# TensorE's loop over the turns of the layer phase, written out over two turns

## The chip, the cores and the metric

One core of one Trainium2 chip. The metric is the device time of one execution in microseconds; lower is better.

## The reference

The input is x, 2 x 2048 tokens of 128 channels in fp32. It is normalised (xn), and two branches start from xn:

```python
x = L0_attn_hidden_states
xn = _layernorm(x, axis=-1)
s = mamba(xn, ...)                  # d_inner 256, 16 states
g = silu(layers(xn, ...))           # six layers
x = x + s * g

for i in range(DEPTH):              # in layers(), DEPTH = 6
    x = attn_layer(shift_tokens(x), Wqkv[i], q_scale[i], k_scale[i], Wo[i]) + x
    x = ffn_layer(shift_tokens(x), ln_g[i], ln_b[i], W1[i], b1[i], W2[i], b2[i]) + x
```

attn_layer is local attention with 16 heads of 64 channels and windows of 32 tokens: each window sees itself and the one before. Queries and keys are normalised to length one, scaled and rotated; then come scores, softmax, the weighted values and the projection Wo. ffn_layer is a LayerNorm, a gated hidden layer of 341 channels (GELU) and an output product.

## The kernel before, in words

The program has four phases: phase_norm, phase_mamba, phase_layers and phase_join. Each engine has its own instruction stream, and they meet through semaphores alone. The change lies in phase_layers, which takes the span from about 1100 us to 4730 us.

phase_layers works in turns. A turn takes 256 tokens of both batches through one layer, so a layer has 8 turns (NT) and six layers have 48 (TURNS). In a turn there are four units (UNITS), s = 0 to 3: a batch and half of the heads. On TensorE a unit consists of

- qk (L788): four groups of four matmuls that make queries and keys, each group into a bank of the ring in PSUM;
- norm_k (L799) and norm_q (L808): sums of squares, 16 and 8 matmuls;
- scores (L819, L825): two matmuls that put the mask into ps_s, and 128 small ones of 64 x 64, one after another with no wait between them;
- turn (L848): eight transposes of the softmax into ps_p, behind one wait for p_normed;
- weigh (L861): 64 matmuls of the turned softmax with the values.

The scores of a unit come one segment later than its qk, turn and weigh two segments later. Beside these stand value (L837), project (L872), average (L884), hidden (L894) and hidden_out (L905), some of which belong to the turn before or the one before that (LAG). The order in body(it) is written out by hand and is the same in each full turn. So each turn has scores four times: at s = 0 for the last unit of the turn before ("first scores"), at s = 1, 2 and 3 for units 0, 1 and 2 ("second", "third", "fourth scores"). Behind the first scores come turn, hidden and norm_k; behind the second turn and norm_k; behind the third turn and project; behind the fourth turn and average.

Between the engines a unit runs so: TensorE's product, ScalarE's squares (L967), VectorE's rotation out of the bank (L1194, which frees it), a transfer that swaps halves (L697), GpSimd's sum (L1115), scores on TensorE, VectorE's scaling and maximum, GpSimd's scaling (L1125), ScalarE's exponential (L996), VectorE's sum (L1239), GpSimd's normalisation (L1133), the transposes on TensorE, ScalarE's copies (L1013, L1020). At the start of a layer (turns 8, 16, ... 40) SyncE loads the weights wqk and parq anew and TensorE waits for them ahead of its first qk.

body(it) is called for it = 0 to AHEAD with a plain number, which writes these turns out in the program, with AHEAD = 2: turns 0, 1 and 2. The loop's own instructions, its COMPARE_BRANCH among them, have line L953. Two partial turns are written out behind it. ScalarE, VectorE and GpSimd have loops of the same form over the same turns, SyncE one inside another; the change leaves them as they are.

Of the kernel before, what the change touches and what calls it, by code (L numbers as in the profile page):

```python
# [57 lines left out]
def wait_alone(eng, sem, value, spare):  # L58

    eng.wait_ge(sem, value)
    eng.sem_inc(spare, 1)  # L62
# [444 lines left out]
TURNS = DEPTH * NT  # L507
AHEAD = max(LAG.values())
# [7 lines left out]
def has_turn(it, lag):  # L516

    return not isinstance(it, int) or lag <= it < TURNS + lag

def has(it, k):

    return not isinstance(it, int) or 0 <= it * UNITS + k < TURNS * UNITS
# [29 lines left out]
def phase_layers(nc, xt, d):  # L553
# [8 lines left out]
    with ExitStack() as ctx:  # L562
# [216 lines left out]
        def _(pe):  # L779
            def qk(it, s, kq, g):  # L780

                b, o = unit(s)
                job = ("qk"[kq] + str(g), s)
                if s % 2 + kq + g == 0:
                    pe.wait_ge(xin_ready, it * 4 + 2 * b + 2)
                wait_free(pe, it, job)
                for c in range(2):
                    last = nc.tensor.matmul(ps_of(job)[:, TILE * c:TILE * (c + 1)], wqk[:, kq, 4 * o + 2 * g + c, :], xin[:, b, :],  # L788
                                            start=True, stop=True)
                last.then_inc(full[bank_of(job)], 1)  # L790

            def norm_k(it, k):

                job = ("nk", k)
                wait_free(pe, it, job)
                pe.wait_ge(squared, (it * UNITS + k) * 4 + 4)
                for half in range(2):
                    for c in range(4):
                        last = nc.tensor.matmul(ps_of(job)[32 * c:32 * c + 32, TILE * half:TILE * (half + 1)], ones_half[:, half, :],  # L799
                                                sqs[:, 1, c, :], start=True, stop=True)  # L800
                last.then_inc(full[bank_of(job)], 1)
# [9 lines left out]
            def scores(it, k):  # L811

                n = it * UNITS + k
                i = (it + (NT - 1 if k < 0 else 0)) % NT
                wait_from(pe, sm_step, n * 4 - 2)
                pe.wait_ge(added[0], n + 1)
                wait_alone(pe, added[1], n + 1, spare["pe"])
                for half in range(2):
                    nc.tensor.matmul(ps_s[:, half, :], ident_b[:], mask[:, bass.ds((i + NT - 1) // NT * MASKW, MASKW)], start=True, stop=False,  # L819
                                     skip_group_check=True)  # L820
                for w in range(NWIN):
                    for c in range(4):
                        for half in range(2):
                            r = slice(64 * half, 64 * half + 64)
                            last = nc.tensor.matmul(ps_s[32 * c:32 * c + 32, half, 64 * pos(w):64 * pos(w) + 64],  # L825
                                                    qr[r, k % 2, c, WIN * w:WIN * (w + 1)],
                                                    kr[r, k % UNITS, c, WIN * w:WIN * (w + 2)], start=False, stop=True,
                                                    skip_group_check=True)
                last.then_inc(scores_done, 1)
# [11 lines left out]
            def turn(it, s):  # L841
                n = it * UNITS + s

                pe.wait_ge(p_normed, n + 1)
                wait_from(pe, ot_ready, n)
                for half in range(2):
                    for k in range(4):
                        last = nc.tensor.transpose(ps_p[:, half, P * k:P * (k + 1)], pr[:, s % 2, half, P * k:P * (k + 1)], ident[:])  # L848
                last.then_inc(turned, 1)
# [16 lines left out]
            def project(t, b):  # L866
                job = (f"wo{b}", None)
                wait_free(pe, t, job)
                pe.wait_ge(ot_ready, t * UNITS + 2 * b + 2)
                for o in range(2):  # L870
                    for c in range(4):
                        last = nc.tensor.matmul(ps_of(job)[:, 0:TILE], wo[:, 4 * o + c, :], ot[:, b, o, c, :],  # L872
                                                start=(o + c == 0), stop=(o + c == 4))
                last.then_inc(full[bank_of(job)], 1)

            def average(t, name):

                job = (name, None)
                wait_free(pe, t, job)
                if name == "mean":  # L880
                    pe.wait_ge(ff_dve, t * 4 + 2)
                else:
                    pe.wait_ge(ff_act, t * 2 + 1)
                nc.tensor.matmul(ps_of(job), mean_w[:], xf[:] if name == "mean" else xsq[:],  # L884
                                 start=True, stop=True).then_inc(full[bank_of(job)], 1)

            def hidden(t, c):
                job = (f"h{c}", None)
                wait_free(pe, t, job)
                if c == 0:  # L890
                    pe.wait_ge(ff_dve, t * 4 + 4)
                m = P if c < 2 else FFR
                for part in range(2):
                    last = nc.tensor.matmul(ring[0:m, bank_of(job) + part, :], w1[:, FF * part + P * c:FF * part + P * c + m],  # L894
                                            xn[:], start=True, stop=True)
                last.then_inc(full[bank_of(job)], 1)

            def hidden_out(t):
                job = ("out", None)
                wait_free(pe, t, job)  # L900
                wait_taken(pe, t, ("h1", None))
                wait_taken(pe, t, ("h2", None))
                for c in range(3):
                    m = P if c < 2 else FFR
                    last = nc.tensor.matmul(ps_of(job), w2[0:m, c, :], gate[0:m, c, :], start=(c == 0), stop=(c == 2))  # L905
                last.then_inc(full[bank_of(job)], 1)

            def body(it):
                if has_turn(it, 0):
                    wait_alone(pe, wqk_in, 32 * (it // NT) + 32, spare["pe"])  # L910
                for s in range(UNITS):
                    if has(it, s):
                        qk(it, s, 0, 0)
                        qk(it, s, 0, 1)
                    if s == 0 and has_turn(it, 2):
                        wait_alone(pe, wf_in, 48 * ((it - 2) // NT) + 48, spare["pe"])
                        hidden(it - 2, 0)
                    if s == 1 and has_turn(it, 2):
                        hidden_out(it - 2)
                    if has(it, s):  # L920
                        qk(it, s, 1, 0)
                        qk(it, s, 1, 1)
                    if has(it, s - 1):
                        scores(it, s - 1)
                    if has(it, s - 2):
                        turn(it, s - 2)
                    if s == 0 and has_turn(it, 2):
                        hidden(it - 2, 1)
                        hidden(it - 2, 2)
                    if s == 2 and has_turn(it, 1):  # L930
                        project(it - 1, 1)
                    if s == 3 and has_turn(it, 1):
                        average(it - 1, "var")
                    if has(it, s):
                        norm_k(it, s)
                        norm_q(it, s)
                    if has(it, s - 2):
                        weigh(it, s - 2)
                    if s == 0 and has_turn(it, 1):
                        wait_alone(pe, wo_in, 16 * ((it - 1) // NT) + 16, spare["pe"])  # L940
                        project(it - 1, 0)
                    if s == 2 and has_turn(it, 1):
                        average(it - 1, "mean")
                    if s in (1, 3) and has(it, s):
                        if s == 1:
                            wait_alone(pe, wv_in, 16 * (it // NT) + 16, spare["pe"])
                        value(it, s // 2)

            pe.wait_ge(consts, 16 * NCONST)
            pe.wait_ge(cleared, 5)  # L950
            for it in range(AHEAD + 1):
                body(it)
            with pe.Fori(AHEAD + 1, TURNS) as it:  # L953
                body(it)
            for it in range(TURNS, TURNS + AHEAD):
                body(it)

# [580 lines left out]
```

## Time and profile before

| | us |
|---|---|
| runs of the kernel before | 4760.04, 4810.10, 4814.46 |
| their median | 4810.1 |
| the profiled execution, its own time | 4760.48 |
| its span, first to last instruction | 4758.7 |
| TensorE busy in it | 3837.3 |
| VectorE busy | 3461.1 |
| ScalarE busy | 2559.0 |
| GpSimd busy | 2204.5 |

PE stands for TensorE's matmuls, PEld for its weight loads (which overlap them), PEldq for instructions of its sequencer, DVE for VectorE, ACT for ScalarE, POOL for GpSimd, SP for SyncE. Times in rows are us from the span's start. L788 is line 788 of the kernel.

### The profile page before, as it was taken

The numbers are of one execution on the slowest core, as the hardware profiler recorded it, in microseconds if no ns is written. First come the engines' busy times: TensorE is split into PE (matmuls) and PEld (weight loads), VectorE is DVE, ScalarE is ACT, GpSimd is POOL, SyncE is SP. The second block draws the span as 40 slices with busy tenths as digits, with TensorE's granted clock in tenths as the row PEclk, the third lists the DMA queues.
The fourth block names the chain that finished last, engine by engine and source line by source line (L and its number), as shares of the span: only waits on it lengthen the run. The fifth ranks groups of instructions, "written<-read, shape, count | busy, mean of one in ns | idle before, by whom it ended". The sixth has DMA issues, their size and how long they took to land. (4 is left out here: it accounts for less than half of the span.)

```text
span 4758.7 us, 129714 instructions
## 1 busy us (share of the span) xinstructions
PE 3837.3 (81%) x50656; PEld 2421.7 (51%) x50848; DVE 3461.1 (73%) x4510; ACT 2559.0 (54%) x3985; POOL 2204.5 (46%) x2059
## 2 busy tenths in 40 slices
PE   3556656656999888988889898888988889898886
PEld 1112222214666566666566665666656666566664
DVE  5777787876877767777677776777767777677774
ACT  2333333334666656666566665666656666566663
POOL 1232333334555545555455554455545555455552
PEclk7677777778999999999999999999999999999998
DMA  1000000004434444443444334434443444443433
GB/s 32 2 3 2 2 2 2 1 2 107 116 95 100 98 105 108 98 98 94 111 102 103 95 94 107 102 97 102 97 111 94 102 98 100 107 102 94 98 94 91
DMA packets 121855, 376.82 MB, mean 79 GB/s; under 512 B 35176, under 2 KB 40944, under 8 KB 111184
## 3 DMA queue, kind: packets, MB, share of 16 engines
q1 hardware_dynamic: 121360, 368.87, 31.6%
q8 instruction: 475, 7.78, 0.7%
q14 instruction: 20, 0.16, 0.0%
HBM read 50.11 MB, written 4.19 MB: 11 GB/s over the span
## 5 line engine op out<-in xcount | busy, mean ns | idle before, releaser
L1125 POOL TENSOR_TENSOR pr<-pr,qinv 128x512 f32<-128x512 f32 x384 | 418.1, 1109 | 1393.9 <-DVE pr L1232 1393.9
L788 PE MATMUL ring<-xin,wqk 128*128 128x256 f32 x3072 | 753.8, 393 | 172.8 <-issue 89.2
L788 PEld LDWEIGHTS ring<-xin,wqk 128*128 128x128 f32 x3072 | 588.2, 195 | 398.9 <-issue 247.0
L393 POOL TENSOR_TENSOR dBu<-dtx,bsp 128x1024 f32<-128x1024 f32 x128 | 323.4, 2529 | 751.7 <-DVE dtx L453 433.8
L967 ACT ACTIVATE sqs<-ring 128x512 f32<-128x512 f32 x768 | 441.5, 593 | 354.8 <-PE ring L788 353.1
L1013 ACT COPY prt<-ps_p 64x1024 f32<-64x1024 f32 x384 | 386.5, 1007 | 379.5 <-PE ps_p L848 377.3
L296 PE MATMUL ps_y<-hc,m_ident 128*128 128x512 f32 x512 | 376.0, 875 | 243.0 <-DVE hc L468 243.0
L1194 DVE SCALAR_TENSOR_TENSOR sines<-ring,parq,tabs 128x512 f32<-128x512 f32 x768 | 570.0, 742 | 0.0
L1239 DVE TENSOR_REDUCE ssum<-pr 128x16 f32<-128x1024 f32 x192 | 234.3, 1220 | 401.7 <-ACT pr L996 399.6
L461 DVE TENSOR_TENSOR_SCAN hs<-dA,state,dBu 128x512 f32<-128x512 f32 x256 | 508.2, 2025 | 21.2 <-POOL dBu L393 21.2
L1115 POOL TENSOR_TENSOR qr<-qr,moved 128x512 f32<-128x512 f32 x384 | 492.1, 1303 | 3.5 <-DMA moved<-sines 3.5
L1115 POOL TENSOR_TENSOR kr<-kr,moved 128x512 f32<-128x512 f32 x384 | 488.2, 1293 | 4.8 <-DMA moved<-sines 4.7
L861 PEld LDWEIGHTS ps_p<-prt,vals 128*64 128x64 f32 x12288 | 377.0, 138 | 120.6 <-issue 120.6
L1194 DVE SCALAR_TENSOR_TENSOR qr<-ring,parq,tabs 128x512 f32<-128x512 f32 x384 | 286.8, 747 | 207.5 <-ACT sqs L967 198.0
L861 PE MATMUL ps_p<-prt,vals 128*64 128x64 f32 x12288 | 402.3, 224 | 39.2 <-issue 39.2
L1133 POOL TENSOR_TENSOR pr<-pr,sinv 128x512 f32<-128x512 f32 x384 | 393.1, 1047 | 61.6 <-DVE sinv L1241 61.5
L837 PE MATMUL ring<-wv,xin 128*128 128x512 f32 x768 | 368.2, 612 | 57.5 <-DVE q_turned L1204 57.2
L872 PE MATMUL ring<-ot,wo 128*128 128x256 f32 x1536 | 395.8, 416 | 1.2 <-ACT ot L1020 1.2
L1194 DVE SCALAR_TENSOR_TENSOR kr<-ring,parq,tabs 128x512 f32<-128x512 f32 x384 | 286.3, 746 | 95.6 <-POOL kinv L1108 48.3
L872 PEld LDWEIGHTS ring<-ot,wo 128*128 128x128 f32 x1536 | 314.7, 210 | 52.6 <-issue 1.4
L1020 ACT COPY ot<-ps_p 128x1024 f32<-128x1024 f32 x192 | 194.3, 1012 | 259.2 <-PE ps_p L861 259.2
L296 PEld LDWEIGHTS ps_y<-hc,m_ident 128*128 128x128 f32 x512 | 122.1, 264 | 410.6 <-DVE hc L468 248.2
(130 smaller groups left out, 6339.5 us busy)
## 6 DMA issues: line engine op xcount, KB each, us to landing
moved<-sines SPq DMA_DIRECT2D x1536, 128.0 KB, 2.4
vals<-vals SPq DMA_DIRECT2D x96, 768.0 KB
tabs<-in_tables SPq DMA_DIRECT2D x49, 512.0 KB, 3.5
vals<-vals SPq DMA_DIRECT2D x96, 128.0 KB
vals<-vhalo SPq DMA_DIRECT2D x96, 128.0 KB
vhalo<-vals SPq DMA_DIRECT2D x95, 128.0 KB, 3.2
wqk<-in_wqk SPq DMA_DIRECT2D x6, 1024.0 KB, 4.8
wv<-in_wv SPq DMA_DIRECT2D x6, 512.0 KB, 4.5
```

The source lines that it names most:

```text
L296: last = nc.tensor.matmul(ps_y[:, h, :], ident[:], hc[:, n % 2, h, :], start=(n == 0), stop=(n == STATE - 1))
L461: i = nc.vector.tensor_tensor_scan(hs[:, n % 2, h, :], dA[:, n % 2, h, :], dBu[:, n % 2, h, :], state[:, n, h:h + 1], ALU.mult, ALU.add)
L788: last = nc.tensor.matmul(ps_of(job)[:, TILE * c:TILE * (c + 1)], wqk[:, kq, 4 * o + 2 * g + c, :], xin[:, b, :], start=True, stop=True)
L837: last = nc.tensor.matmul(ring[:, bank_of(job) + n, :], xin[:, b, P * i:P * (i + 1)], wv[:, 512 * n:512 * (n + 1)], start=True, stop=True)
L861: last = nc.tensor.matmul(ps_p[64 * half:64 * half + 64, c // 2, at:at + 2 * WIN], vals[:, k, DH * head:DH * (head + 1)], prt[:, half, k, ...
L872: last = nc.tensor.matmul(ps_of(job)[:, 0:TILE], wo[:, 4 * o + c, :], ot[:, b, o, c, :], start=(o + c == 0), stop=(o + c == 4))
L967: nc.scalar.activation(sqs[:, kq, 2 * g:2 * g + 2, :], ps_of(job), ACT.Square).then_inc(squared, 1)
L1013: last = nc.scalar.copy(prt[r, :, :, :, lower].rearrange("p h k c q -> p (h k c) q"), ps_p[r].rearrange("p h (m q) -> p (h m) q", q=WIN))
L1115: last = nc.gpsimd.tensor_tensor(v, v, moved[:, kq, c:c + 2], ALU.add)
L1125: nc.gpsimd.tensor_tensor(v, v, factor.unsqueeze(2).broadcast_to([P, NWIN, 2 * WIN]), ALU.mult).then_inc(q_scaled, 1)
L1133: last = nc.gpsimd.tensor_tensor(v, v, factor.unsqueeze(2).broadcast_to([P, NWIN, 2 * WIN]), ALU.mult)
L1194: t = nc.vector.scalar_tensor_tensor(out=out, in0=ps_of(job).rearrange("p (c t) -> p c t", c=2), scalar=parq[:, kq:kq + 1], in1=tabs[:, ba ...
```

## The change

The number of turns written out ahead of TensorE's loop goes from three to four, and the loop's body holds two turns: it runs for two = 2 to 23 and calls body for turns 2 x two and 2 x two + 1, that is for turns 4 to 47. The work, its order and its waits stay.

```diff
--- before.py
+++ after.py
@@ -948,10 +948,11 @@
 
             pe.wait_ge(consts, 16 * NCONST)
             pe.wait_ge(cleared, 5)
-            for it in range(AHEAD + 1):
-                body(it)
-            with pe.Fori(AHEAD + 1, TURNS) as it:
-                body(it)
+            for it in range(AHEAD + 2):
+                body(it)
+            with pe.Fori((AHEAD + 2) // 2, TURNS // 2) as two:
+                body(two * 2)
+                body(two * 2 + 1)
             for it in range(TURNS, TURNS + AHEAD):
                 body(it)
 
```

## Rows read from the trace of the kernel before

**Rows 1.** The page's part 1: busy us, share of the span, instructions

```profile
PE 3837.3 (81%) x50656; PEld 2421.7 (51%) x50848; DVE 3461.1 (73%) x4510; ACT 2559.0 (54%) x3985; POOL 2204.5 (46%) x2059
```

**Rows 2.** Stretches: us, PE, PEld, DVE, ACT, POOL busy (x), PEclk, DMA, GB/s

```profile
1255.10:1323.40 68.30, 64.88 (x1051) 44.69 (x1048) 54.47 (x80) 46.04 (x72) 39.12 (x40) 1.00 0.44 106
1323.40:4627.30 3303.90, 2918.20 (x45515) 2015.20 (x45686) 2406.16 (x3477) 2022.05 (x3168) 1715.93 (x1760) 0.97 0.41 100
```

**Rows 3.** PE's groups by line: busy us, mean ns, idle before us, what ended it

```profile
L788 PE MATMUL ring<-xin,wqk 128*128 128x256 f32 x3072 | 753.8, 393 | 172.8 <-issue 89.2 <-DMA parq<-in_parq 58.8 <-DVE xin L1166 13.1
...
L848 PE MATMUL ps_p<-l_ident,pr 128*128 128x128 f32 x1536 | 230.6, 285 | 120.4 <-issue 112.5 <-POOL pr L1133 7.4
```

**Rows 4.** Line L953, TensorE's sequencer: duration ns min/median/max, first and last start

```profile
L953 PEldq COMPARE_BRANCH  x45: 83/3482/3945, 1364.3 to 4668.1; - x45
```

**Rows 5.** PE in order of time around a jump: start us, us

```profile
1961.28 1.98 PE L837 MATMUL ring<-wv,xin 128*128 128x512 f32 x4 [0.73 <-DVE q_turned L1204]
1965.33 1.99 PE L788 MATMUL ring<-xin,wqk 128*128 128x256 f32 x8 [2.07 <-issue]
```

**Rows 6.** PE in order of time, third scores of a loop turn

```profile
2153.46 1.59 PE L825 MATMUL ps_s<-kr,qr 64*32 64x64 f32 x128
2154.98 0.77 PE L848 MATMUL ps_p<-l_ident,pr 128*128 128x128 f32 x5
2158.58 0.55 PE L848 MATMUL ps_p<-l_ident,pr 128*128 128x128 f32 x3 [2.83 <-issue]
2158.97 5.30 PE L872 MATMUL ring<-ot,wo 128*128 128x256 f32 x16
```

**Rows 7.** The same view: third and fourth scores of turn 2, first of turn 3

```profile
1269.18 1.60 PE L825 MATMUL ps_s<-kr,qr 64*32 64x64 f32 x128
...
1284.83 1.48 PE L825 MATMUL ps_s<-kr,qr 64*32 64x64 f32 x128
...
1302.98 1.65 PE L825 MATMUL ps_s<-kr,qr 64*32 64x64 f32 x128
```

**Rows 8.** DMA queue of instructions: packets, MB; 2111.7 to 2186.3, then 1228.8 to 1294.1

```profile
q8 instruction: 10, 0.16, 1.0%
...
q8 instruction: 8, 0.13, 0.9%
```

**Rows 9.** PE in order of time, fourth scores of a loop turn

```profile
2245.91 1.44 PE L825 MATMUL ps_s<-kr,qr 64*32 64x64 f32 x122
2248.16 0.31 PE L825 MATMUL ps_s<-kr,qr 64*32 64x64 f32 x6 [0.81 <-issue]
```

**Rows 10.** PEld in order of time, right behind scores in turn 0

```profile
1124.94 0.79 PEld L799 LDWEIGHTS ring<-sqs,ones_half 128*32 128x32 f32 x16 [2.40 <-issue]
```

**Rows 11.** PE: first scores of turn 4; fourth of 46, first of 47

```profile
1374.73 1.76 PE L825 MATMUL ps_s<-kr,qr 64*32 64x64 f32 x128
...
4585.94 1.49 PE L825 MATMUL ps_s<-kr,qr 64*32 64x64 f32 x128
...
4606.74 1.76 PE L825 MATMUL ps_s<-kr,qr 64*32 64x64 f32 x128
```

**Rows 12.** PE: third and fourth scores of turns 3 and 47

```profile
1337.41 1.55 PE L825 MATMUL ps_s<-kr,qr 64*32 64x64 f32 x128
...
1354.01 1.44 PE L825 MATMUL ps_s<-kr,qr 64*32 64x64 f32 x122
...
4641.27 1.55 PE L825 MATMUL ps_s<-kr,qr 64*32 64x64 f32 x128
...
4657.62 1.43 PE L825 MATMUL ps_s<-kr,qr 64*32 64x64 f32 x122
```

**Rows 13.** Stretches behind and ahead of the stall of rows 6, columns as rows 2

```profile
2160.10:2163.30 3.20, 3.20 (x10) 2.59 (x9) 0.90 (x1) 1.08 (x2) 2.13 (x3) 0.55 0.74 169
2145.95:2149.40 3.45, 3.45 (x11) 1.62 (x9) 0.00 (x0) 2.37 (x3) 3.45 (x4) 1.00 0.00 0
```

**Rows 14.** Line L68, TensorE's sequencer, 2111.7 to 2186.3, columns as rows 4

```profile
L68 PEldq ALU_OP  x29: 32/32/36, 2120.1 to 2182.7; - x29
```

## The prediction

> **What bounds the kernel now.** I read the page's busy shares first, then the stretches of the layer phase, then TensorE's own rows in order of time. TensorE has the largest share of the whole program, 81% [rows 1]. The work falls into turns, and two kinds can be compared: turn 2, written out in the program, and the 44 turns behind it, in which TensorE runs its loop. Turn 2 took 68.30 us, from just behind the start of its second scores to the same place a turn later, with TensorE busy for 64.88 of them (95%). The 44 later turns took 3303.90 us, 75.09 each, with TensorE busy 66.3 and VectorE 54.7 [rows 2]. So the same work takes 6.8 us longer in the loop, VectorE's load is the same (54.5 in turn 2), and TensorE idles 8.8 us a turn in place of 3.4. TensorE is the bound, and what it loses in the loop is where a change to that loop can pay: 44 x 6.8 = 299 us in all.
>
> The idle time has two main places. One is the head of the turn: L788 waited 89.2 us for "issue", which is nothing that another engine did, and L848, the transposes of the softmax, 112.5 us [rows 3]. For the first the cause is plain. The jump back at L953 takes 3482 ns by the median, and 83 ns the one time that it isn't taken [rows 4]. TensorE has some work queued, so the array stands still for about 2.1 us of it [rows 5]. For the second no jump is near. In a loop turn the array stops for 2.83 us after five of eight transposes, in the middle of one group that has a single wait in front, just behind the third of the turn's four scores [rows 6]. In turn 2 the distance from third to fourth scores shows nothing of the kind: 1269.18 to 1284.83, 15.65 us [rows 7].
>
> **Where the second stall comes from.** Instructions arrive by a queue of their own, in packets: ten of 0.16 MB together in one loop turn, eight of 0.13 MB in turn 2 [rows 8], 16 KB each. A loop turn has 1038 loads, as many matmuls and 74 register, semaphore and branch instructions, 2150 in all, so it is fetched anew in every turn and a packet holds about 256 instructions (2150 in some 8.4 packets, and two fetches more for the jump and what was read ahead). The stalls without a wait lie on that grid: the one behind the third scores comes at load 677 of the turn, and a smaller one, in 5 turns of 45, at load 926, inside the fourth scores after 122 of 128 matmuls [rows 9]. Between them are 249 loads, 249 matmuls and 14 others: 512, twice 256. Scores are 256 instructions that run in 1.5 us, so a packet that holds little else is used up before the next is there. I take this for the cause: third scores fill one packet nearly exactly (they begin 11 instructions ahead of its start). In the turns written out one scores group lies exactly on a packet, in turn 0, and a gap of 2.40 us follows it [rows 10], in which a wait for a bank may have its part; all those of turns 1 and 2 lie across two packets and show none.
>
> The page "Runtime: NRT & Kernel Launch" of the Trainium skill, section "Instruction fetch mechanics", says that crossing such a border is mostly hidden; the 2.83 us above say that here, behind scores, it is not. By that rule the second stall would have another cause and would stay, which is the first rival below.
>
> **The change part by part.**
> 1. *Jumps.* The loop now starts at turn 4 and jumps back ahead of turns 6, 8, ... 46: 21 jumps for 44. Layer starts are turns 8, 16, ... 40, all at a jump that stays; there TensorE waits for weights (58.8 us in 5 waits [rows 3]) and the jump is hidden in both kernels. Of the 39 jumps that show, 23 go and 16 stay. Price: from fourth scores of a turn to first scores of the next it is 18.15 us without a jump (1284.83 to 1302.98 [rows 7]); over the 39 turns with a visible one the mean is 21.07, the first 20.72 (from 1354.01) and the last 20.80 [rows 11, 12]. Over the 23 that go, the excess over 18.15 sums to 69 us (3.0 each, the clock losses in it included). The shortest of the 39 is 20.3 and the longest 22.2, so the bounds are 2.15 and 4.05 us each, 49 to 93 us in all.
> 2. *Place of the code.* The loop now begins one written-out turn later. Such a turn is 1038 loads, 1038 matmuls and 37 waits, 2113 instructions, which is 8 x 256 + 65. So in the first turn of the body everything moves by 65 against the packets, in the second by 65 + 2150 = 167 modulo 256. Counted on from load 677, which starts a packet, the four scores of a loop turn now begin at 189, 241, 245 and 12 of theirs; in the first turn 254, 50, 54 and 77, in the second 100, 152, 156 and 179. The third scores leave their packet in both turns. Price: from third to fourth scores the mean over 45 turns is 18.06 us (first 16.60, last 16.35 [rows 12]), against 15.65; 2.41 x 45 = 108 us. That the mean is above both rows is the clock: in 24 turns the granted clock falls behind the stall (0.55 in the stretch 2160.10 to 2163.30, most of it at 1.2 GHz, ahead of the stall 1.00 [rows 13]), and 16 matmuls at L872 take 5.30 us [rows 6].
> 3. *A new full packet.* In the first turn of the body the first scores begin at 254, all but exactly on a packet. That is 22 turns. Nothing of before shows its cost there. The low bound is 0: second and fourth scores, at 241 and 12, stall in few turns, and where a stall is 2 us without a clock loss the stretch grows by only 0.7 to 1.0 (16.35 to 16.60 for 15.65). The high bound is what the third scores cost, 2.41 x 22 = 53 us. I take 0.8 each, 18 us, since no large transfer of values is under way at that place, as it is at the third scores.
> 4. *Registers.* Wait values now come from 2 x two and 2 x two + 1. One L68 group has 29 such instructions a turn already, of 32 ns each [rows 14]. If each turn gets three or four more and they are about 0.1 us apart, mostly behind queued matmuls, that costs 0.1 us a turn, 5 us in all; low bound 0, the high one is the last rival.
> 5. Every other engine keeps its loop and its waits; the semaphores count as before. What is late next, with the stalls gone, is what turn 2 shows: waits of 0.2 to 0.8 us for VectorE and GpSimd.
>
> Sum: 69 + 108 - 18 - 5 = 154 us. The profiled execution took 4760.5 us (span 4758.7), so 4606. The runs shown are 4760.0, 4810.1 (the median) and 4814.5, and the profiled one agrees with the lowest. If in the two others the clock falls in the 21 remaining turns too, at some 2.5 us each, that is an estimated 52 us, just their distance, and it goes with the stall. So I don't add those 50 us to the forecast, but a few, and put it at **4615 us**, 4.1% under the median.
>
> **The rivals.**
> - *Only the jumps pay.* The stall at L848 has a cause other than the packets' borders, or the borders move otherwise than I count, so that it stays in nearly all turns. For: I infer the grid from a handful of places. Against: 512 instructions between two of them, and none in turns 1 and 2. Time: 4760 - 69 to 4810 - 69, 4691 to 4741, say 4725: 1.8% under the median.
> - *The gain is swallowed.* TensorE runs ahead, but VectorE and GpSimd can't keep 68 us a turn for long, and waits grow elsewhere. Turn 2 speaks against it, but it is one turn. A branch that costs about 108 ns, as "Advanced Engine Details and Errata" of the Trainium skill (section "Control Flow Timing") has it, would give the same picture: 23 of them are 2.5 us. The 3482 ns of L953 contradict it for this loop. Time: the mean of the runs shown, 4795, no change.
> - *Slower.* The register work grows by more than half. In the stretch ahead of each scores TensorE's sequencer is not ahead of the array, since it must itself wait there, and each added instruction shows at about 0.1 us. It decides from 154 / 44 = 3.5 us a turn, 35 instructions more on the present 74, all exposed. Doubled (74 more, 7.4 us a turn) it gives 4760 + 326 - 159 = 4927. With turns of full packets twice as frequent as I count it would need fewer.
>
> **How the numbers follow.** Forecast 0.66, only the jumps 0.17, swallowed 0.11, slower 0.06. A measurement of this kernel can tell about 2% from no change. Of the forecast's cases nearly all are faster by more than that; of "only the jumps" about a third is. Faster 0.71, same 0.24, slower 0.05. The low end is 4760.5 - 93 - 108 = 4560, nothing lost for the new packet; the high end reaches into "only the jumps": 4740.
>
> **What would show it.** In the profile after: L953's branch 22 times, each still over 3 us; L788 "issue" idle near 37 us in 16 waits; L848 "issue" idle down from 112.5 to under 50 us, and where it stays, behind first scores and every second turn. Some 18.5 packets of instructions in two turns. A mean clock in the loop above 0.97, and a second turn of each pair near 68.5 us, the first near 71.5 to 72.5. The prediction is wrong if L848 behind the third scores still idles 2 us in every turn, if the pair's two turns are alike, or if waits for VectorE at L837 and L788 grow by what the stalls lose.

## The result, and the profile after

| | before | after |
|---|---|---|
| median of four runs each, us | 4791.0 | 4654.9 |
| lowest and highest | 4760.0, 4814.5 | 4653.5, 4658.2 |
| profiled execution, its own time | 4760.5 | 4654.2 |
| span | 4758.7 | 4652.4 |

The ratio is 0.9721, with a 95% interval of 0.9653 to 0.9789: 2.8% faster. The runs of after also lie closer together, within 5 us where before had 54. The spread of before has gone with the stall behind the third scores, as the prediction's sum assumed; the experiments below agree, with 54 us again where the stall stays (256 fillers) and 17 us where the code is only moved (161).

Page of the kernel after, parts 1 and 3 (busy us, share, instructions; then the queue of instructions: packets, MB, share):

```profile
PE 3801.5 (82%) x50848; PEld 2383.4 (51%) x50848; DVE 3499.2 (75%) x4510; ACT 2559.6 (55%) x3985; POOL 2208.0 (47%) x2059
...
q8 instruction: 451, 7.39, 0.7%
```

TensorE has 36 us less to do than in [rows 1], although the work is the same: in the loop it spends 82 us at its lower clock where it had spent 181. VectorE has 38 us more to do, and its work is the same too. That second number was not expected and turns out to matter.

TensorE's groups by line, after (columns as in [rows 3]):

```profile
L788 PE MATMUL ring<-xin,wqk 128*128 128x256 f32 x3072 | 747.7, 391 | 135.0 <-DMA parq<-in_parq 59.4 <-issue 36.8 <-DVE sines L1195 20.8
...
L837 PE MATMUL ring<-wv,xin 128*128 128x512 f32 x768 | 368.5, 613 | 57.8 <-DVE q_turned L1205 57.6
L872 PE MATMUL ring<-ot,wo 128*128 128x256 f32 x1536 | 352.6, 383 | 2.1 <-ACT ot L1021 1.2 <-issue 0.9
L825 PE MATMUL ps_s<-kr,qr 64*32 64x64 f32 x24576 | 306.3, 226 | 22.1 <-issue 22.1
...
L848 PE MATMUL ps_p<-l_ident,pr 128*128 128x128 f32 x1536 | 213.8, 280 | 47.8 <-POOL pr L1134 28.9 <-issue 18.9
```

Against [rows 3], "issue" at L788 falls from 89.2 to 36.8 us, and at L848 from 112.5 to 18.9. The branch (columns as in [rows 4]) runs 22 times, and a taken one is no cheaper than it was:

```profile
L953 PEldq COMPARE_BRANCH  x22: 83/3394/3934, 1503.0 to 4568.7; - x22
```

The same 44 turns as in [rows 2], again from just behind second scores to the same place, and the packets of one pair of turns in the view of DMA queues (stretch 2076.0 to 2219.5):

```profile
1321.00:4528.00 3207.00, 2884.90 (x45673) 1978.43 (x45672) 2443.13 (x3477) 2022.55 (x3169) 1719.83 (x1760) 0.99 0.43 103
```

```profile
q8 instruction: 19, 0.31, 0.9%
```

3303.9 us have become 3207.0, 97 less. The rest of the 106 us of span lies outside the loop: 2 us ahead of it, and some 7 behind, where the written-out end had a stall of its own in before and has none now.

To see where the 97 us lie, I took the start of every scores group from the trace. The table has the mean distance in us, over turns 3 to 47 before and 4 to 46 after. "Even" turns come first in the loop's body, "odd" ones second, with the jump at their end.

| | before, all | after, even | after, odd |
|---|---|---|---|
| second to third scores | 14.58 | 15.43 | 14.42 |
| third to fourth | 18.06 | 15.67 | 15.58 |
| fourth to first of the next turn, no layer start | 21.07 | 19.65, no jump | 21.57, jump |
| the same, layer start | 32.11 | | 32.62 |
| first to second | 20.07 | 20.96 (ahead of even) | 20.08 (ahead of odd) |

Summed over the 44 turns: third to fourth scores -109 us. The 23 turns that lost their jump -35. The 16 visible jumps that stay +9.5, layer starts +2.5, first to second scores +20, second to third +15. That makes the measured -97.

The two +20 and +15 are new stalls. TensorE in order of time, after, first turn of a pair (columns: start us, us, line, tiles, count, idle time ahead):

```profile
1514.79 1.60 PE L825 MATMUL ps_s<-kr,qr 64*32 64x64 f32 x128
1516.36 0.33 PE L848 MATMUL ps_p<-l_ident,pr 128*128 128x128 f32 x1
1517.68 0.93 PE L848 MATMUL ps_p<-l_ident,pr 128*128 128x128 f32 x7 [0.99 <-issue]
...
1535.93 1.28 PE L825 MATMUL ps_s<-kr,qr 64*32 64x64 f32 x104
1538.24 0.43 PE L825 MATMUL ps_s<-kr,qr 64*32 64x64 f32 x24 [1.03 <-issue]
1538.60 1.09 PE L848 MATMUL ps_p<-l_ident,pr 128*128 128x128 f32 x8
...
1551.38 1.58 PE L825 MATMUL ps_s<-kr,qr 64*32 64x64 f32 x128
1552.89 1.09 PE L848 MATMUL ps_p<-l_ident,pr 128*128 128x128 f32 x8
1553.82 3.62 PE L872 MATMUL ring<-ot,wo 128*128 128x256 f32 x16
```

The last three lines stand where [rows 6] had 2.83 us of idle time and then 5.30 us for L872. Both are gone. The first scores now have a stall one transpose behind them (expected; in 16 of 22 turns over 0.45 us, 1.2 us each by the weight loads). The second scores have one inside them, after 104 of 128 matmuls (not expected; in all 22 turns, 1.2 us). Both groups end with a packet: by a count of TensorE's instructions they begin at 252 and 48 of theirs, so they use up 256 and 208 instructions in 1.5 us from there.

### The profile page after: what moved, and what is told of

Its sections match the earlier page's. It is cut to its first block and busy times, and to the rows that moved or that the text cites. A ratio compares the mean times of both kernels' runs of the same rounds, so it can differ in the third digit from the quotient of the medians.

```text
span 4652.4 us, 129712 instructions
## 1 busy us (share of the span) xinstructions
PE 3801.5 (82%) x50848; PEld 2383.4 (51%) x50848; DVE 3499.2 (75%) x4510; ACT 2559.6 (55%) x3985; POOL 2208.0 (47%) x2059
## 5 line engine op out<-in xcount | busy, mean ns | idle before, releaser
L1126 POOL TENSOR_TENSOR pr<-pr,qinv 128x512 f32<-128x512 f32 x384 | 422.1, 1120 | 1347.0 <-DVE pr L1233 1347.0
L788 PE MATMUL ring<-xin,wqk 128*128 128x256 f32 x3072 | 747.7, 391 | 135.0 <-DMA parq<-in_parq 59.4
L788 PEld LDWEIGHTS ring<-xin,wqk 128*128 128x128 f32 x3072 | 583.0, 194 | 363.4 <-issue 198.4
L837 PE MATMUL ring<-wv,xin 128*128 128x512 f32 x768 | 368.5, 613 | 57.8 <-DVE q_turned L1205 57.6
L872 PE MATMUL ring<-ot,wo 128*128 128x256 f32 x1536 | 352.6, 383 | 2.1 <-ACT ot L1021 1.2
L825 PEld LDWEIGHTS ps_s<-kr,qr 64*32 64x32 f32 x24576 | 270.2, 105 | 108.7 <-issue 107.4
```

The costliest lines, as they stand in the source:

```text
L837: last = nc.tensor.matmul(ring[:, bank_of(job) + n, :], xin[:, b, P * i:P * (i + 1)], wv[:, 512 * n:512 * (n + 1)], start=True, stop=True)
L1126: nc.gpsimd.tensor_tensor(v, v, factor.unsqueeze(2).broadcast_to([P, NWIN, 2 * WIN]), ALU.mult).then_inc(q_scaled, 1)
```

## Why a turn without a jump still isn't a turn 2

Turn 2 took 18.15 us from fourth to first scores. The even turns of after take 19.65, without a jump and without a stall. All engines in order of time, after, end of turn 4:

```profile
1429.87 2.49 POOL L1126 TENSOR_TENSOR pr<-pr,qinv 128x512 f32<-128x512 f32 x2 [5.40 <-DVE pr L1233]
1429.88 1.58 DVE L1279 SCALAR_TENSOR_TENSOR xsq<-xf,par,l_rstd 128x512 f32<-128x512 f32 x1 [0.17 <-issue]
...
1431.50 1.15 DVE L1282 TENSOR_SCALAR xn<-xsq,par 128x512 f32<-128x512 f32 x1
...
1432.57 0.44 DVE L1205 STREAM_TRANSPOSE q_turned<-ring 128x256 f32<-128x256 f32 x1
...
1433.14 1.98 PE L837 MATMUL ring<-wv,xin 128*128 128x512 f32 x4 [1.29 <-DVE q_turned L1205]
1433.14 2.06 DVE L1167 COPY xin<-xt 64x256 f32 x2
...
1435.33 1.59 PEld L788 LDWEIGHTS ring<-xin,wqk 128*128 128x128 f32 x8 [1.04 <-issue]
1435.33 1.99 PE L788 MATMUL ring<-xin,wqk 128*128 128x256 f32 x8 [0.22 <-DVE xin L1167]
```

Columns are as above, with the engine named. Read it backwards. TensorE's next turn needs xin, which VectorE copies at L1167. VectorE gets there only after the FFN's normalisation (L1279, L1282) and q_turned (L1205). That chain sets the end here, and TensorE waits on it twice, 1.29 and 0.22 us. The first of the two waits is no product of the change. It stood in the page of before, in this row:

```profile
L837 PE MATMUL ring<-wv,xin 128*128 128x512 f32 x768 | 368.2, 612 | 57.5 <-DVE q_turned L1204 57.2
```

57 us over 46 turns are 1.2 us a turn, in before as in after, and turn 2 had none of it. So turn 2 was a turn that VectorE entered with work in hand. And the chain has grown. VectorE's line of the normalisation (duration ns min/median/max), before, then after:

```profile
L1278 DVE SCALAR_TENSOR_TENSOR xsq<-xf,par,l_rstd x48: 743/747/1516, 1224.3 to 4714.5; 128x512 f32<-128x512 f32 x48
```

```profile
L1279 DVE SCALAR_TENSOR_TENSOR xsq<-xf,par,l_rstd x48: 744/1590/1601, 1222.4 to 4608.2; 128x512 f32<-128x512 f32 x48
```

It is the same instruction, and it takes 747 ns before and 1590 after, in 43 of 48 turns. Those 43 x 0.84 us are 36 us, nearly all of the 38 us by which VectorE grows in the page. In the rows above it begins 10 ns behind GpSimd's L1126. In turn 2 of the same kernel it began 0.16 us ahead of it (1289.73 and 1289.89), and near the jump of [rows 5] 0.25 us ahead (1958.86 and 1959.11 in the trace of before); both times it took 0.75 us. The two go together in the traces of all kernels of this document: L1279 (in some of them L1278 or L1280) takes over 1.2 us 442 times, each time with an instruction of GpSimd's that had begun or begins at most 15 ns behind it, and 0.75 us wherever GpSimd's begins 50 ns behind it or later, or none runs. No run moved the one against the other and left all else as it was, so that is a tie and not yet a cause.

## The experiments

Each is compared with the kernel before on its own chip. "In the loop" is the time of the 44 turns, 3303.9 us before and 3207.0 after. For a kernel with another number of turns written out it is the same 44 turns.

**Move the code, change nothing else.** 161 instructions that only raise a spare semaphore stand ahead of the layer phase in the kernel before.

```diff
+            for _ in range(161):
+                pe.sem_inc(spare["pe"], 1)
             pe.wait_ge(consts, 16 * NCONST)
```

> The kernel before with one turn per jump, and 161 instructions that only count a spare semaphore put ahead of TensorE's first wait of the layer phase. All work, all waits and all 44 jumps stay; only the place of TensorE's code against the packets of 256 instructions moves, so that no scores fill a packet (they begin at 94, 146, 150 and 173). If the place makes the stall behind the third scores: the distance from third to fourth scores falls from 18.06 to 15.6 us in every turn, no issue gap at L848, the jumps keep their 3.4 us, and the time is 80 to 108 us under the kernel before, about 4690. If the stall has another cause (data traffic, or the jump): third to fourth scores stays near 18 us and the time within 10 us of the kernel before.

4679.4 us, ratio 0.9775 (0.9702 to 0.9848). In the loop it took 3205.4 us: all that the changed kernel gains there, with all 44 jumps in place. The total is 126 us under before's median of 4804.9 on that chip, where 80 to 108 were expected. Third to fourth scores fell to 15.6 us, and L848's "issue" from 112.5 us to:

```profile
L848 PE MATMUL ps_p<-l_ident,pr 128*128 128x128 f32 x1536 | 210.6, 280 | 38.2 <-POOL pr L1135 33.1 <-issue 5.1
```

The loop begins 24 us later than in before, which is why the total is that much over the changed kernel's. Of these, 16 us are the instructions: they take 24.7 us (0.15 us each), of which the first 9 or so lie beside a wait that before has too. The other 8 us arise in turns 0 to 2, whose scores now lie at other places as well (third to fourth scores of turn 2: 17.40 us for 15.65). The stall is a matter of place.

**The control: a whole packet of them.** 256 in place of 161, so that every instruction of the loop keeps its place in its packet.

> Control: the kernel before with 256 such instructions at the same place, one packet in full, so that the code's place against the packets is what it was. If only the place matters: third to fourth scores 18.06 us as before, the same gaps at the same instructions, and the time within 15 us of the kernel before (the instructions themselves lie under the wait for constants). If the added instructions help or hurt by themselves, or delay TensorE at the start so that the phases of data traffic shift: a change of more than 20 us.

4836.6 us, ratio 1.0077 (1.0034 to 1.0121): 32 us over before's median, where at most 15 were expected. In the loop 3302.2 us, 2 less than before, with the gaps at the same instructions. The rest is the fillers' price at the start, where the first product of the layer phase begins 28 us later. So the fillers by themselves do nothing for the loop:

```profile
L848 PE MATMUL ps_p<-l_ident,pr 128*128 128x128 f32 x1536 | 231.6, 285 | 122.2 <-issue 114.5 <-POOL pr L1135 6.5
```

**Move the changed kernel's code.** 55 of them in the changed kernel, meant to take first scores off the packet's end.

> The changed kernel with 55 such instructions ahead of the layer phase, so that the scores of the first turn of the body begin at 51, 103, 107 and 130 and those of the second at 153, 203, 207 and 230 of their packets. If the stalls that are left in the first turn (behind its first scores at 252, inside its second at 48) come from the place: they go, first to second scores falls from 21.1 to 20.0 and second to third from 15.5 to 14.4 us there, and the time is 22 x 2.2 = 48 us under the changed kernel, about 4607. The fourth scores at 230 may stall in a few turns. If those stalls are made by the jump ahead of them: no change against the changed kernel, 4655. Against the one-turn loop with 161 such instructions it has 23 visible jumps fewer and else no stalls in either: the difference of the two is the price of the jumps alone, 23 x 2.9 = 67 us if a jump costs what it did between fourth and first scores, under 35 if the other engines take half of it back.

4706.0 us, ratio 0.9832 (0.9760 to 0.9904), 51 us worse than the changed kernel: a miss, and a useful one. The stalls at the scores mostly went (second to third 14.43 us in both turns). But the target of the jump now lay six instructions ahead of a packet's border (four of the sequencer, a weight load and its matmul). TensorE in order of time around a jump of this kernel:

```profile
1954.75 1.98 PE L837 MATMUL ring<-wv,xin 128*128 128x512 f32 x4 [1.29 <-DVE q_turned L1207]
1958.78 0.48 PE L788 MATMUL ring<-xin,wqk 128*128 128x256 f32 x1 [2.06 <-issue]
1961.75 3.35 PE L788 MATMUL ring<-xin,wqk 128*128 128x256 f32 x7 [2.49 <-issue]
```

One matmul, and then a second wait of 2.49 us (behind all 16 visible jumps, 2.25 to 5.84 us by the weight loads, 3.7 by the mean). Then the next matmuls run at the lower clock, with 0.50 granted from 1961.7 to 1965.2: 3.35 us for seven. Fourth to first scores took 26.28 us with the jump. The instruction queue's packets lie as far apart: one starts at 1955.8, behind the branch (1954.9), and the next at 1958.9 only. The target's place matters as much as that of a dense group.

**One turn per jump, at a good place.** The kernel before with five turns written out ahead of the loop in place of three, and nothing else.

```diff
-            for it in range(AHEAD + 1):
+            for it in range(AHEAD + 3):
                 body(it)
-            with pe.Fori(AHEAD + 1, TURNS) as it:
+            with pe.Fori(AHEAD + 3, TURNS) as it:
```

> The kernel before with five turns written out in place of three, and the loop of one turn per jump from turn 5: 42 jumps in place of 44, of which 37 are visible. Its scores begin at 63, 115, 119 and 142 of their packets, and nothing is added. If the place of the code gives the gain: no stall behind any scores, fourth to first scores 21.5 us with each jump as in the run with 161 added instructions, 73.2 us from second scores of turn 3 over 44 turns less two jumps (3205 less 4 us), and 4650 to 4660 us in all, the time of the changed kernel, which has half the jumps. If halving the jumps gave the changed kernel's gain: near 4790.

4654.4 us, ratio 0.9700 (0.9643 to 0.9757), 3206.3 in the loop. This equals the changed kernel, with 42 jumps in place of 21. The halved number of jumps, the point of the change by its name, brings nothing that a better place doesn't bring: 22 x (0.9 + 1.0) us of new stalls in the body of two turns eat up 23 x 1.9 us of jumps.

**All turns written out.** No loop and no jump; each turn then lies 65 instructions further on than the one before.

```diff
-            for it in range(AHEAD + 1):
-                body(it)
-            with pe.Fori(AHEAD + 1, TURNS) as it:
-                body(it)
-            for it in range(TURNS, TURNS + AHEAD):
+            for it in range(TURNS + AHEAD):
                 body(it)
```

> The kernel before with all 48 turns written out on TensorE: no loop and no jump at all, 102,000 instructions. A written-out turn is 2113 instructions, so each turn lies 65 further on against the packets, and the four scores pass through all places. If scores that fill a packet stall and others don't: issue gaps behind or inside scores in about one turn of four, where scores begin between about 235 and 52, and none in the others; a turn without one takes 69.7 us, set by VectorE, and not 68.3 as turn 2 did; 4590 to 4610 us in all. If the stalls come with jumps or with data traffic at set places of the turn: either none, and 4575 us, or at the third scores of every turn, and near 4680.

4631.4 us, ratio 0.9658 (0.9601 to 0.9715), 3170.7 in the loop: 20 to 40 us short of what I expected. It gives a map of the stall, since the third scores pass through all places of a packet:

| third scores begin at | turns | with a stall | gap, us |
|---|---|---|---|
| 0 to 53 | 10 | 8 | 3.3 to 4.9 |
| 57 to 216 | 29 | 0 | |
| 220 to 252 | 9 | 9 | 0.6 to 3.3 |

In each of the 17 the gap lies on the border of a packet, to within an instruction or two. One of them, with TensorE in order of time:

```profile
1696.20 0.38 PE L819 MATMUL ps_s<-mask,ident_b 128*128 128x512 bf16 x1 [0.19 <-issue]
1696.51 1.46 PE L825 MATMUL ps_s<-kr,qr 64*32 64x64 f32 x113
1701.50 0.47 PE L825 MATMUL ps_s<-kr,qr 64*32 64x64 f32 x15 [3.54 <-issue]
```

Second and first scores stall at 243 to 255 and 0 to 15 only, for 0.5 to 1.6 us. The kernel also settles the floor. With no jump at all, fourth to first scores took 19.33 us, and not turn 2's 18.15.

**A smaller transfer.** Why is the third scores' stall the largest? The spread of the values (L703, 768 KB) runs about then. Here it moves 64 of 1024 columns. This kernel leaves that part of the values out (GpSimd first sets their tile to zero, and the engines wait for that too), so its result is not the reference's.

```diff
-                sp.dma_start(vals[WIN:, 0:2, :], vals[0:P - WIN, 2:4, :]).then_inc(vals_in, 16)
+                sp.dma_start(vals[WIN:, 0:2, 0:DH], vals[0:P - WIN, 2:4, 0:DH]).then_inc(vals_in, 16)
```

> The kernel before, with code, jumps and places as they were, but the large transfer that spreads the values (L703, 768 KB twice a turn) moves 64 of its 1024 columns: the values of 15 of 16 heads aren't spread for most keys, and zeros or old values stand there. With all turns written out, third scores lost 3.3 to 4.9 us at bad places and first, second and fourth 0.7 to 1.6. If the difference is that the instruction packet waits among this transfer, which is under way at the third scores only: the gap behind the third scores falls from 2.57 us to 1 us or less, third to fourth scores from 18.06 to below 16.3, in-loop time by 80 us or more, about 4700 in all. If the third scores are slow to be fed for another reason (their order in the turn, the other engines): third to fourth scores stays above 17.5 and the time within 30 us of the kernel before.

4677.7 us, ratio 0.9792 (0.9750 to 0.9834); 3230.2 in the loop, 74 less than before for 80 or more expected. With the code at the same place, the gap behind the third scores fell from 2.57 to 0.88 us by the weight loads, and third to fourth from 18.06 to 15.64 us. TensorE in order of time:

```profile
2141.10 0.77 PE L848 MATMUL ps_p<-l_ident,pr 128*128 128x128 f32 x5 [0.21 <-POOL pr L1133]
2142.93 0.55 PE L848 MATMUL ps_p<-l_ident,pr 128*128 128x128 f32 x3 [1.07 <-issue]
...
2155.25 1.43 PE L825 MATMUL ps_s<-kr,qr 64*32 64x64 f32 x122
2158.03 0.31 PE L825 MATMUL ps_s<-kr,qr 64*32 64x64 f32 x6 [1.34 <-issue]
```

The instruction queue's own packets, in the traces of before and of this kernel, show why. In before, the next packet starts 2.11 us after the third scores enter theirs (mean of turns 4 to 46), with all 16 DMA engines busy until then. It takes 1.21 us, and the weight loads go on 1.43 us behind its end. With the small transfer it starts after 0.62 us, and the other two times are 1.04 and 1.38. So the stall has two causes that are both needed for its size: a dense group at the end of a packet, and a large transfer that makes the next packet late. The fourth scores, though, now stall in 21 turns for 1.95 us (7 turns and 0.73 before), and fourth to first took 22.2 us. I can't say why.

**Take VectorE's chain off the path.** In the changed kernel, VectorE makes q_turned ahead of the FFN's normalisation.

```diff
+                    if has(it, s):
+                        turn_norm(it, s)
                     if s == 3 and has_turn(it, 1):
                         normed(it - 1)
-                    if has(it, s):
-                        turn_norm(it, s)
```

> The changed kernel with two steps of VectorE's body exchanged in the last segment: turn_norm (the transpose out of the bank that value's second half waits for) now ahead of normed. Theory: with TensorE's stalls gone VectorE is late at L837 (57.6 us in 46 waits), since its normed step (L1279) takes 1.59 us in place of 0.75 when GpSimd's scaling starts beside it, and stands ahead of the transpose. Then the exchange takes up to 1.2 us from each turn's fourth to first scores (19.65 to about 18.4), the wait at L837 nearly vanishes, and the time falls by 25 to 50 us. Rival: the wait moves to the next thing that VectorE has to do (shift_in for L788, the rotation of the next unit), since VectorE is the bound in that stretch as a whole: the wait at L837 goes but one of the same size comes at L788, and the time stays within 15 us.

4620.8 us, ratio 0.9648 (0.9577 to 0.9718), 34 us under the changed kernel. Turns without a jump stayed at 19.65; turns with one fell from 21.57 to 19.65 too. TensorE's groups say what happened:

```profile
L788 PE MATMUL ring<-xin,wqk 128*128 128x256 f32 x3072 | 745.2, 389 | 172.6 <-DVE xin L1167 87.0 <-DMA parq<-in_parq 58.7 <-DVE sines L1195 26.9
L837 PE MATMUL ring<-wv,xin 128*128 128x512 f32 x768 | 355.8, 606 | 0.0
```

L837 no longer waits, so TensorE reaches its branch earlier, and the 3.4 us of the jump lie beside the wait for xin. "Issue" has left the row of L788: the jump is free, and VectorE's copy sets the end in every turn. The time is in the range expected, but not for the reason given: the wait moved to xin, as the rival had it (87.0 us, 17.9 in the changed kernel), and the gain came from the jumps.

**The same on the kernel with one turn per jump**, then also with the copy of xin moved ahead of the normalisation.

> As the kernel with five turns written out and a jump in each turn, and VectorE's turn_norm ahead of normed as in the run with these two exchanged. There, fourth to first scores fell to 19.65 us in turns with a jump too. If a jump costs only what TensorE is later than VectorE at the head of the turn: every turn takes 69.7 us, jump or not, 3125 to 3135 us over the 44 turns, and 4575 to 4585 us in all, 70 to 80 under the changed kernel, with 37 visible jumps of 3.4 us each. If a jump costs its own idle time in any case: 21.5 us stay and the time is 4640 to 4655.

4579.2 us, ratio 0.9545 (0.9489 to 0.9600); fourth to first 19.68 with a jump in each turn.

```diff
+                    if s == 3 and has_turn(it, 0) and not (isinstance(it, int) and it + 1 == TURNS):
+                        shift_in(it + 1, 0)
...
-                    if s == 3 and has_turn(it, 0) and not (isinstance(it, int) and it + 1 == TURNS):
-                        shift_in(it + 1, 0)
```

> The same, and VectorE makes the next turn's xin of batch 0 (shift_in) in the segment's front, behind the fourth unit's rotations, in place of last. If the 19.65 us from fourth to first scores are set by VectorE's chain up to xin (L788 waits for it at the head of the turn): this distance falls towards the 18.15 us of turn 2, the jump shows in part again since TensorE is early now, and the time falls by 10 to 60 us against the kernel without this step. If VectorE's whole work in the segment is the bound, the wait moves behind it, to the rotations of the next unit or the scaling of the fourth scores, and the time stays within 10 us.

4543.8 us, ratio 0.9476 (0.9420 to 0.9531): the best of all, 5.2% under before. Fourth to first scores took 18.88 us with a jump in each turn. This is its L788, with "issue" back as its largest avoidable wait, and 44 turns in 3093.8 us:

```profile
L788 PE MATMUL ring<-xin,wqk 128*128 128x256 f32 x3072 | 741.8, 388 | 145.1 <-DMA parq<-in_parq 58.6 <-issue 56.0 <-DVE sines L1194 17.5
```

**Are half the jumps worth something now?** The changed kernel with both of VectorE's steps.

> The changed kernel (two turns per jump) with both of VectorE's steps, turn_norm ahead of normed and shift_in in front, as in the run of 4543.8 us that has five turns written out and a jump in every turn. If two turns per jump are worth nothing once jumps are nearly hidden: it is slower than that run by its own stalls at first and second scores, 22 x 1.5 to 2.1 us, so 4570 to 4590. If jumps still cost what shows between fourth and first scores there (18.9 against at best 18.15): the 22 saved give back up to 17 us of it, 4560 to 4575.

4580.3 us, ratio 0.9592 (0.9553 to 0.9631), which is worse than one turn per jump. A turn without a jump took 18.46 us here, one with it 18.83: the jump is down to 0.4 us. The stalls of the body of two turns stayed:

```profile
L825 PE MATMUL ps_s<-kr,qr 64*32 64x64 f32 x24576 | 306.0, 225 | 24.2 <-issue 24.2
L848 PE MATMUL ps_p<-l_ident,pr 128*128 128x128 f32 x1536 | 213.2, 279 | 51.8 <-POOL pr L1134 29.3 <-issue 22.4
```

**VectorE's first step alone, on the kernel before.**

> The kernel before with VectorE's turn_norm ahead of normed, nothing else: 44 jumps, third scores still filling a packet. If the jump is hidden once TensorE doesn't wait for that transpose: fourth to first scores falls from 21.07 to about 19.7 in the 39 turns, third to fourth stays at 18.06, and the time is 50 to 60 us under the kernel before. If hiding needs the stall-free third scores too (VectorE is ahead again behind a stall, and TensorE is later at the head of the turn): 20.5 us or more stay, and the gain is under 25 us.

4759.5 us, ratio 0.9955 (0.9915 to 0.9996), a gain of 2 to 41 us, as the second of the two expectations has it, where it gave 34 us on the changed kernel and 75 on the one with five turns written out (4654.4 to 4579.2). In the profiled execution the loop took 3316.9 us, 13 more than before:

```profile
1323.40:4640.30 3316.90, 2946.38 (x45498) 2058.52 (x45673) 2460.72 (x3476) 2018.04 (x3169) 1722.13 (x1760) 0.95 0.41 100
```

TensorE's mean clock is 0.95 there against 0.97 in [rows 2]. The time at the lower clock rose from 181 to 314 us. The gap behind the third scores is still there (2.82 us by the median), and fourth to first scores took 20.89 us with L788 waiting 132.7 us for xin: what the step saves in waiting, the clock takes back. The place has to be mended first.

## Why the prediction came out as it did

**Right: where the time goes, and the packets.** The two stalls are the jump and a border of a packet behind a dense group. The first scores of the first turn were counted to begin at 254 and lie at 252, the third at 54 and lie at 52. The pair of turns fetched 19 packets, for 18.5. Third to fourth scores gave 109 us in 44 turns where the prediction had 108 in 45. "Issue" at L788 is 36.8 us for 37, and at L848 18.9 for "under 50". That moving code is by itself enough is shown by the 161 fillers and their control of 256. The rule of "Runtime: NRT & Kernel Launch" of the Trainium skill (section "Instruction fetch mechanics"), that such a crossing is mostly hidden, holds here for all but a few of the eight crossings of a turn. It does not hold for the dense groups: up to 4.9 us when all turns are written out. Two readings of the prediction were a little off, and nothing hangs on them: a loop turn has 77 register, semaphore and branch instructions in the trace, not 74 (2153 in all), and the stall inside the fourth scores is there in 9 turns of 45, not 5. The second scores of before, taken to stall in few turns, do so in 15, for 0.6 us.

**Missed: the jumps, 69 us forecast, 35 measured.** The step took turn 2's 18.15 us as what a turn takes without a jump. It takes 19.3 (all turns written out) to 19.65, since TensorE waits for VectorE at L837 then. Turn 2 isn't steady. The prediction named this case as the rival "swallowed", set against it only that turn, and treated it as all or nothing. It holds in part, 1.5 us a turn. The mark that I gave for it, a growing wait at L837, did not show: 57.2 us before and 57.6 after. The wait was there all along, and the row with it was in the page of before; I read the excess over turn 2 as the jump's alone, where 1.2 us of it was this wait. A jump itself is worth 1.9 us (21.57 against 19.65). The 16 that stay cost 0.6 us more each than the same 16 before, 9.5 us together. The normalisation's 0.84 us more would explain it, which no run shows by itself.

**Missed: new full packets, 18 us forecast, 35 measured.** The price of one was right (0.88 us a turn behind the first scores; 0.8 taken). But I looked only for groups that begin at a packet's start. The second scores, at 48, were taken to lie across two packets and be safe. They run through the last 208 instructions of theirs, and that is enough: 1.01 us a turn more. The full map of the third scores has stalls up to place 53.

**Missed small ones.** The registers cost nothing where 5 us were taken: the trace has 147 of these instructions for a pair, against 154 for two turns before, since some work on them is now done once for two turns. The written-out end lost a stall, 7 us that no step had.

Set against the 154 us of the sum, the jumps fell short by 34, the kept jumps by 9.5, the packets by 17 and layer starts by 2.5. The third scores gave 1 more, and registers, the start and the end gave back 14.5. That makes some 106, as the profiled executions show.

**Of the rivals**, "only the jumps pay" is refuted by the fillers: it had the pieces the wrong way round, the jumps paid least. The register rival is refuted by the count. The taken branch stays at 3394 ns by the median, and the one not taken at 83. The price of some 108 ns for a compare-and-branch in "Advanced Engine Details and Errata" of the Trainium skill (section "Control Flow Timing") is near the second kind alone.

**The mark with the two kinds of turns** was badly chosen. From second scores to second scores the even turns take 70.8 us and the odd 72.7, but from first to first both take 71.7: the new stalls lie in one turn and the jump in the other.

**Open:** when a packet is asked for (the traces show when it starts); why two of ten turns with third scores at 0 to 53 show no stall; why a smaller transfer makes the fourth scores wait longer; and whether GpSimd's start is what doubles L1279.

## What to carry to other kernels

Where an engine shows idle time for "issue" inside a group that has no wait, count its instructions modulo 256 and see whether the gap lies on a border. If it does, moving the code can pay: here it was worth 2 to 3% for nothing, and 55 fillers at a worse place lost 1.1%. An unrelated edit ahead of the loop can do the same. So compare two kernels only with their places in view. Take the floor of a loop's turn from a steady turn, and before paying for fewer jumps look whether the engine waits for another one right behind the jump: reordering that other engine's work gave more (75 us, then 35 more) than halving the jumps, and made them nearly free. And mend what stalls in mid-turn first: the same step gave 75 us behind that mending and some 21 (2 to 41) ahead of it.

## What the runs showed of the hardware that I had not expected

- A jump to a target six instructions ahead of a packet's border waits twice: in the rows above the array stands for 2.06 us ahead of the first matmul and for 2.49 behind it.
- The same border costs 0.88 us with a small transfer under way and 2.57 with one of 768 KB.
- A VectorE instruction with the same operands took 747 ns in one kernel and 1590 in the other (medians), the longer time only where one of GpSimd's had begun by then.
- An instruction that only raises a semaphore isn't free: 55, 161 and 256 of them took 8.3, 24.7 and 39.3 us, 0.15 us each. Since some 9 us of that lie beside a wait, they moved the start of the layer phase by nothing, 16 and 28 us.
